# Attention over an image: chunk 0's softmax in two passes, with projections and turns of v in the main loop

### What does this kernel compute?

```python
t = einsum('bchw,oc->bohw', x, Wt) + bt
Q, V, K = t[:, :96], t[:, 96:192], t[:, 192:]      # each (B, 96, N)
score = einsum('bcq,bck->bqk', Q, K) / sqrt(96)
index = softmax(score, axis=1)                     # over q
out = einsum('bcq,bqk->bck', V, index)
y = einsum('bchw,oc->bohw', out, Wd) + bd + x
```

### Which lines change?

Chunk 0 becomes two passes: pass 0 over q tiles 0 to 7, pass 1 over q tiles 8 to 31, which makes nine passes (`PASSES`). The maximum of pass 0 comes from 8 products, that of pass 1 is joined over all 32. A DMA copies chunk 0's `k_hi` to a second place for the second set of maximum rows. The sums of pass 0 are kept in `acc_first`, multiplied by a factor exp(old maximum - new maximum) and added to those of pass 1. The tiles k2 to k7 and the turns of v2 to v7 go through `y_bank` at fixed tiles of the loop, and POOL makes the low halves of P for the 8 tiles of pass 0 from a float32 copy in SBUF (`p_full`). Smaller parts: the bias bound goes through the same turned statistics as the others, some memsets move between engines and places, and the statistics are turned before q3 and v7 are projected.

```diff
-    HELD = 5
-    FIRST_TILES = "v0 k0 v1 q0 v2 v3 q1 v4 v5 q2 v6 v7 q3".split()
-    V_TURN_EARLY = {2: 0, 4: 1, 6: 2}
+    FIRST_QB = 2
+    PASSES = [(0, 0, KT * FIRST_QB), (0, KT * FIRST_QB, QT)] + [(c, 0, QT) for c in range(1, CHUNKS)]
+    FROM_PSUM = 3
+    Y_AT = {(0, 0): ("k", 2), (0, 2): ("k", 3), (0, 4): ("k", 4), (0, 6): ("v", 2),
+            (1, 1): ("v", 3), (1, 5): ("v", 4), (1, 9): ("v", 5), (1, 13): ("v", 6), (1, 17): ("v", 7),
+            (1, 21): ("k", 5), (2, 5): ("k", 6), (2, 10): ("k", 7)}
+    WD_AT = (1, 19)
+    FACTOR_AT = (1, 3)
+    EARLY_MAXES = 4
...
+    JOIN_AT = [2 * (BASE[1] - BASE[0]) // 2 - 1] + [BASE[p + 1] - BASE[p] - 4 for p in range(1, LAST_PASS)]
+    POOL_LO = list(range(BASE[1]))
+    POOL_BEHIND = {("k", 2): [0], ("k", 3): [1, 2], ("k", 4): [3, 4], ("v", 2): [5, 6]}
...
+            sp.wait_ge(tile_hi_done, 1)
+            sp.dma_start(k_hi[0:L, pass_cols(1)], k_hi[0:L, pass_cols(0)]).then_inc(keys_again, 16)
             move_max_rows(0)
...
+            def pool_lo(g):
+                n = POOL_LO.index(g)
+                pool.wait_ge(p_done, g + 1)
+                nc.gpsimd.tensor_tensor(p_lo[:, g % P_RING, :], p_full[:, n % 2, :], p_hi[:, g % P_RING, :],
+                                        ALU.subtract).then_inc(pool_lo_done, 1)
...
-            for step, (kind, i) in enumerate(QK[HELD:]):
-                make_tile(kind, i)
-                if step < CHUNKS:
-                    for n in range(KT * step, KT * (step + 1)):
-                        max_product(0, n)
-                if step in V_TURN_EARLY:
-                    turn_v(V_TURN_EARLY[step])
+            make_tile("v", 7)
+            max_product(0, 0)
+            max_product(0, 1)
+            turn_v(0)
+            max_product(0, 2)
+            make_tile("q", 4)
+            max_product(0, 3)
+            max_product(0, 4)
+            make_tile("q", 5)
+            max_product(0, 5)
+            max_product(0, 6)
+            turn_v(1)
+            max_product(0, 7)
+            make_tile("q", 6)
+            max_product(1, 0)
+            max_product(1, 1)
+            make_tile("q", 7)
+            max_product(1, 2)
+            make_tile("k", 1)
+            max_product(1, 3)
+
+            for g0 in range(0, TILES, 2):
...
+                    lo_scores(g)
+                    hi_scores(g)
+                    for n in maxima_at(p, r)[0]:
+                        max_product(p + 1, n)
+                    if (p, r) in Y_AT:
+                        kind, i = Y_AT[p, r]
+                        if kind == "v":
+                            turn_v(i)
+                        else:
+                            make_tile(kind, i)
+                    for n in maxima_at(p, r)[1]:
+                        max_product(p + 1, n)
...
+                if g in POOL_LO:
+                    n = POOL_LO.index(g)
+                    if n >= 2:
+                        act.wait_ge(pool_lo_done, n - 1)
+                    full = p_full[:, n % 2, :]
+                else:
+                    full = s
+                nc.scalar.activation(full, s, ACT.Exp, bias=P_SHIFT, scale=exp_scale).then_inc(p_done, 1)
```

More of the change, by code:

```diff
@@ new lines, in attention_conv_kernel @@
+    BASE = [sum(end - first for _, first, end in PASSES[:p]) for p in range(len(PASSES) + 1)]
+    TILES = BASE[-1]
+    MAX_BASE = [b for b in BASE]
+    PASS_OF = [p for p, (_, first, end) in enumerate(PASSES) for _ in range(first, end)]
+    QK = [(name[0], int(name[1:])) for name in "k0 q0 q1 q2 q3 q4 q5 q6 q7 k1 k2 k3 k4 k5 k6 k7".split()]
+    FROM_PSUM = 3
+    TILE_BANK = {"k0": "s0", "q0": "s1", "q1": "s2", "q2": "a0", "q3": "a1", "q4": "a0", "q5": "a1", "q6": "a0",
+                 "q7": "a1"}
@@ new lines, in attention_conv_kernel @@
+    Y_USES = [(name[0], int(name[1:])) for name in "v0 v1 k1 k2 k3 k4 v2 v3 f0 v4 v5 v6 v7 k5 k6 k7".split()]
+    Y_AT = {(0, 0): ("k", 2), (0, 2): ("k", 3), (0, 4): ("k", 4), (0, 6): ("v", 2),
[4 more added lines that the diff above has]
+    EARLY_MAXES = 4
+    MAX_AT = []
+    for p in range(LAST_PASS):
+        pairs = (BASE[p + 1] - BASE[p]) // 2
+        first, end = (0, pairs - 1) if p == 0 else (1, pairs - 2)
+        start = EARLY_MAXES if p == 0 else 0
+        due = BASE[p + 2] - BASE[p + 1] - start
+        MAX_AT.append({2 * (first + i): range(start + i * due // (end - first), start + (i + 1) * due // (end - first))
+                       for i in range(end - first)})
@@ L249, in cols, with pass_cols, max_cols, tile_bank @@
             return slice(j * CHUNK, (j + 1) * CHUNK)
-        def wait_tile_free(eng, u):
-            if u < HELD:
+        def pass_cols(p):
+            return cols(p)
+        def max_cols(p):
+            return cols(0 if p <= 1 else p)
+        def tile_bank(kind, i):
+            name = f"{kind}{i}"
+            return by_name[TILE_BANK[name]] if name in TILE_BANK else y_bank
+        def wait_qk(eng, kind, i):
+            u = QK.index((kind, i))
+            if u < FROM_PSUM:
                 eng.wait_ge(tile_lo_done, u + 1)
             else:
[L256 to L262, removed]
-            else:
-                eng.wait_ge(copy_lo_done, u - HELD + 1)
+                eng.wait_ge(copy_lo_done, u - FROM_PSUM + 1)
+        def wait_s_free(eng, g):
+            if g in POOL_LO:
+                eng.wait_ge(p_done, g + 1)
+            else:
+                eng.wait_ge(p_lo_done, g + 1 - sum(h <= g for h in POOL_LO))
+        def wait_p_lo(eng, g):
+            if g in POOL_LO:
+                eng.wait_ge(pool_lo_done, POOL_LO.index(g) + 1)
+            else:
+                eng.wait_ge(p_lo_done, g + 1 - sum(h <= g for h in POOL_LO))
+        def wait_y_free(eng, kind, i):
+            at = Y_USES.index((kind, i))
+            if at == 0:
+                eng.wait_ge(scale_step, 3)
+            elif Y_USES[at - 1][0] == "v":
+                eng.wait_ge(v_copy_done, Y_USES[at - 1][1] + 1)
+            elif Y_USES[at - 1][0] == "f":
+                eng.wait_ge(factor_done, 1)
+            else:
+                eng.wait_ge(tile_copied, QK.index(Y_USES[at - 1]) - FROM_PSUM + 1)
         block = ctx.enter_context(nc.Block())
@@ L314, in _ @@
             nc.gpsimd.memset(stats[:, :], 0.0).then_inc(columns_set, 1)
+            pool.wait_ge(columns_set, 2)
+            nc.gpsimd.memset(x_lo[R:RB, :, 1, :].bitcast(F32), 1.0).then_inc(x_ones_set, 1)
+            for j in range(CHUNKS):
+                pool.wait_ge(x_hi_done, 2 * j + 1)
+                if j == 0:
+                    pool.wait_ge(x_ones_set, 1)
+                nc.gpsimd.tensor_tensor(x_lo[:, j, 0, :], x_stage[:, j, 0, :], x_hi[:, j, 0, :], ALU.subtract)\
+                    .then_inc(xa_lo_done, 1)
+            pool.wait_ge(xa_lo_done, CHUNKS)
             nc.gpsimd.memset(v_ops[:, :, L:L + 1], 1.0).then_inc(columns_set, 1)
@@ L338, in copied_v_lo @@
                                         ALU.subtract).then_inc(v_lo_done, 1)
-            for u in range(HELD, len(QK)):
+            copied_v_lo(0)
+            for u in range(FROM_PSUM, QK.index(("q", 6))):
                 copy_lo(u)
[L342 to L353, removed]
+            copied_v_lo(1)
+            for u in range(QK.index(("q", 6)), QK.index(("k", 1))):
+                copy_lo(u)
+            def pool_lo(g):
[3 more added lines that the diff above has]
+                                        ALU.subtract).then_inc(pool_lo_done, 1)
@@ new lines, in _ @@
+            for kind, i in Y_USES[2:Y_USES.index(("v", 7))]:
+                if kind == "f":
+                    continue
+                if (kind, i) in POOL_BEHIND:
+                    for g in POOL_BEHIND[kind, i]:
+                        pool_lo(g)
+                if kind == "v":
+                    copied_v_lo(i)
+                else:
+                    copy_lo(QK.index((kind, i)))
+                if (kind, i) == ("v", 2):
+                    pool_lo(POOL_LO[-1])
+                    for half in range(2):
+                        pool.wait_ge(acc_out[half], 1)
+                    nc.gpsimd.tensor_tensor(acc_first[:, :, 0:L], acc_first[:, :, 0:L], acc_first[:, :, L + 1:V2],
+                                            ALU.add).then_inc(first_joined, 1)
+                    pool.wait_ge(wd_landed, 16)
+                    pool.wait_ge(scale_step, V_POWER_KNOWN)
+                    nc.gpsimd.tensor_tensor(wd_in[0:L, :], wd_in[0:L, :], v_power[0:L, :].broadcast_to([L, C]),
+                                            ALU.mult).then_inc(wd_scaled, 1)
+                if (kind, i) == ("v", 5):
+                    pool.wait_ge(first_joined, 1)
+                    pool.wait_ge(factor_done, 1)
+                    nc.gpsimd.tensor_tensor(acc_first[:, :, 0:L + 1], acc_first[:, :, 0:L + 1],
+                                            first_factor[:, :].unsqueeze(2).broadcast_to([P, KT, L + 1]), ALU.mult)\
+                        .then_inc(first_joined, 1)
@@ L355, in _ @@
```

(220 more changed lines are left out.)

331 lines of the change are left out of this document (141 added, 190 removed).

### What did one profiled run look like?

One profiled execution on the slowest core, in us unless ns is written; L12 is line 12 of the kernel. 1 busy time (PEld: TensorE's weight loads), 2 busy tenths in 40 slices (PEclk: granted clock), 3 DMA queues, 4 the chain that ended last, 5 costly groups with the idle time before them and its releaser, 6 DMA issues.

```text
span 446.8 us, 10406 instructions; the slowest of 8 cores (442.9 to 446.8 us)
## 1 busy us (share of the span) xinstructions
PE 416.1 (93%) x3316; PEld 267.7 (60%) x3316; DVE 372.2 (83%) x633; ACT 314.9 (70%) x604; POOL 47.4 (11%) x51
## 2 busy tenths in 40 slices
PE   1967778999999999999999999999999999999996
PEld 0643334666666656666666666666666666666664
DVE  6965774899699978998899989997999799976655
ACT  3734456878877767777777677767777777778883
POOL 4622353011110001000100010001000000001000
PEclk9995898999999999999999999999999999999998
DMA  7800001000000011000200020002000110011201
GB/s 171 254 6 0 0 0 38 2 2 0 2 3 1 1 27 46 2 1 2 73 1 2 1 71 1 2 1 73 1 1 1 40 36 1 0 38 37 72 2 37
DMA packets 9014, 11.76 MB, mean 26 GB/s; under 512 B 3041, under 2 KB 4034, under 8 KB 8962
## 3 DMA queue, kind: packets, MB, share of 16 engines
q1 hardware_dynamic: 8674, 10.79, 8.6%
q10 hardware_dynamic: 288, 0.30, 0.4%
HBM read 7.92 MB, written 3.15 MB: 25 GB/s over the span
## 4 chain that ended last, share of the span: by engine, by line
PE 78%; DVE 7%; issue 5%; DMA 5%; SPq 3%; ACT 1%; DVEq 0%; ACTq 0%
PE acc_bank L473 26%; PE m_bank L379 13%; PE s_bank L453 11%; PE s_bank L447 11%; PE s_bank L448 11%; DMA k_hi<-max_rows 3%; DMA x_stage<-x_parts 2%; SPq L272 2%; DVE part_max L725 2%; DVE p_lo L838 1%; PE y_bank L507 1%; DVE x_part_max L747 1%; DVE y_sb L833 1%; SPq L278 1%; PE y_bank L434 1%
## 5 line engine op out<-in xcount | busy, mean ns | idle before, releaser
L653 ACT ACTIVATE p_hi<-s_bank 128x512 f16<-128x512 f32 x255 | 151.6, 594 | 88.8 <-PE s_bank L453 88.5
L838 DVE TENSOR_TENSOR p_lo<-s_bank,p_hi 128x512 f16<-128x512 f32 x255 | 174.7, 685 | 40.8 <-ACT s_bank L654 39.1
L725 DVE TENSOR_REDUCE part_max<-m_bank 128x1 f32<-128x512 f32 x256 | 169.9, 680 | 18.7 <-PE m_bank L379 18.0
L654 ACT ACTIVATE s_bank<-s_bank 128x512 f32<-128x512 f32 x255 | 152.5, 598 | 0.0
L473 PE MATMUL acc_bank<-v_ops,p_hi 128*128 128x193 f16 x1024 | 146.4, 247 | 0.0
L473 PE MATMUL acc_bank<-v_ops,p_lo 128*128 128x97 f16 x1024 | 140.5, 207 | 0.2 <-DVE p_lo L838 0.2
L473 PEld LDWEIGHTS acc_bank<-v_ops,p_lo 128*128 128x128 f16 x1024 | 99.2, 98 | 16.5 <-issue 4.7
L473 PEld LDWEIGHTS acc_bank<-v_ops,p_hi 128*128 128x128 f16 x1024 | 100.4, 98 | 13.5 <-issue 0.8
L379 PE MATMUL m_bank<-q_hi,k_hi 96*128 96x512 f16 x256 | 98.2, 389 | 6.7 <-DVE part_max L725 6.7
L453 PE MATMUL s_bank<-k_hi,q_hi 98*128 98x512 f16 x255 | 97.0, 381 | 3.1 <-DMA k_hi<-max_rows 2.6
L447 PE MATMUL s_bank<-k_lo,q_hi 96*128 96x512 f16 x255 | 96.8, 380 | 1.5 <-DVE p_lo L838 1.5
(11 more groups left out here) (150 smaller groups left out, 246.2 us busy)
## 6 DMA issues: line engine op xcount, KB each, us to landing
x_stage<-x_parts SPq DMA_DIRECT2D x16, 256.0 KB, 8.7
y_sb<-x SPq DMA_DIRECT2D x8, 384.0 KB, 3.5
y<-y_sb SPq DMA_DIRECT2D x14, 192.0 KB, 2.4
y<-y_sb SPq DMA_DIRECT2D x4, 96.0 KB, 1.9
w_in<-w_parts ACTq DMA_DIRECT2D x2, 144.0 KB, 4.5
k_hi<-max_rows SPq DMA_DIRECT2D x16, 1.0 KB, 2.0
w_in<-w_parts SPq DMA_DIRECT2D x1, 144.0 KB, 3.3
wd_in<-wd SPq DMA_DIRECT2D x1, 72.8 KB
```

Of the source, the lines that this page charges most:

```text
L653: nc.scalar.activation(p_hi[:, g % P_RING, :], s, ACT.Exp, bias=P_SHIFT, scale=scale)
L654: nc.scalar.activation(s, s, ACT.Exp, bias=P_SHIFT, scale=scale).then_inc(p_done, 1)
L725: nc.vector.tensor_reduce(part_max[:, kt, qb:qb + 1], m_bank[n % M_RING][:, :], axis=AX.X, op=ALU.max)\
L838: nc.vector.tensor_tensor(p_lo[:, g % P_RING, :], s_bank[g % S_RING][:, :], p_hi[:, g % P_RING, :], ALU.subtract).then_inc(p_lo_done, 1)
```

### How fast was the old version?

| | |
|---|---|
| median of 3 runs | 447.28 us (446.98 to 450.47) |
| profiled execution | 448.41 us, span 446.8 us, cores 442.9 to 446.8 us |
| PE busy | 416.1 us (93%) |
| DVE busy | 372.2 us (83%) |
| ACT busy | 314.9 us (70%) |
| POOL busy | 47.4 us (11%) |
| chain that ended last | PE 78%, DVE 7%, issue 5%, DMA 5% |

### What was predicted before the run?

The prediction took TensorE to bound the loop. Starting the first exponential 24.2 us earlier, less 13.8 us of work coming back inside the loop, gave a net 10.4 us and 436.5 us, between 429 and 443.

### Faster or slower?

Faster: a run takes 0.78% less time than it did.

Over 20 runs of each kernel, the changed kernel takes 445.13 us (median) and the kernel before 448.78 us. The ratio is 0.9922, with a 95% interval of 0.9906 to 0.9938: faster by 0.8%, or 3.5 us. The prediction said 436.5 us, between 429 and 443, and faster by over 1%.

The account below looks back on a forecast made before the run.

Parts of the forecast that it names:

- the source of the gain: Prologue: only waiting and slow clock are saved; the work moves into a loop that TensorE bounds; net 10.4 us.
- The start of the loop: End of the prologue: first exponential at 48.5 us instead of 72.73, 24.2 us earlier.
- 21 ScalarE passes: Prologue after the scales (32.96 us): ScalarE needs about 21 passes at 0.59 us pitch, some 12 us.
- What comes back in chunk 0: Inside the loop: 20 maximum products 4.4 us, k projections 1.17 each, one turn 0.4, extra pass boundary 2.0.
- VectorE adds little in pass 1: Pass 1: VectorE has 56 operations at 0.60 us pitch, 34 us in about 38, so it adds little.
- The projections of k6 and k7: Inside the loop: two of six k projections moved there, at 1.17 us each; all six 7.0 us.
- The six later chunk boundaries are 46.6 us apart and stay so: Loop after chunk 0: the spacing of the six later boundaries stays at 46.6 us, adding nothing.
- the strongest way to the other side: First passes: VectorE's maxima and POOL's queue starve the first by 8 us, VectorE-bound pass 1 adds 4; about 449 us.

### Why was the prediction wrong?

The prediction had the source of the gain right (waiting and slow clock of the prologue, with the moved work coming back in the loop), charged too little for what came back, and put the later boundaries at no change, which failed: 10.4 us were forecast, 3.5 came. In parts, with the profiles of both kernels read on the same core (core 2, where the whole gain is 1.8 us):

- **The start of the loop: right for the changed kernel.** The first exponential of the softmax was forecast at 48.5 us. It starts at 47.3 us, on the slowest core at 47.9. (The forecast counted 21 ScalarE passes up to there, though its own list gives 20; that is 0.6 us.) As a difference, 24.2 us, it holds for the slowest cores alone (72.7 to 47.9, 24.8 us). Core 2 of the kernel before starts at 69.8, as most of its cores do, and there the gain is 22.5 us.
- **What comes back in chunk 0: mis-sized by 3 us.** The work moved into the loop over chunk 0 (twenty maximum products, four k projections, a turn of v) and the boundary between its two passes had been summed to 11.5 us; the gain falls by 14.5 us between the first exponential and the copy of chunk 0's sums (22.5 to 8.0). The forecast said that VectorE adds little in pass 1. From 80 to 90 us, in pass 1, VectorE was busy for 9.89 of 10 us. When its maxima were reduced over only half the columns, the two passes became 1.8 and 1.7 us shorter. The forecast had spread VectorE's work over the whole of pass 1, while the maxima have to fit in 18 of its 24 tiles.
- **The projections of k6 and k7, made during chunk 1: right.** Forecast 2.3 us, measured 2.4 us in the first chunk that follows.
- **"The six later chunk boundaries are 46.6 us apart and stay so": the step that failed.** From the copy of chunk 0's sums to that of chunk 6's the changed kernel took 285.6 us instead of 279.7, and without k6 and k7 that is some 3.6 us more. The forecast put this term at nothing. The first high matmul of a chunk waits for two rows of maxima, which come by DMA with next to no slack (0.3 us of wait even where nothing disturbs them). At two boundaries they landed late, with waits of 2.1 and 1.0 us on the slowest core (1.9 and 1.5 on core 2) and a stretch of lower clock behind the longer one. In both places a block of instructions came in while the rows were under way. The kernel before had this at one boundary only (1.0 us on core 2). So the change altered the moment at which the blocks come in against the boundaries, though it did not touch the later boundaries themselves. When 48 waits that are met at once were put ahead of TensorE's first matmul, which moves the blocks and leaves the order of work as it was, the late boundary moved: the one with 2.1 us went to 0.3, and another, with an instruction block at 391.0 us now, went from 0.4 to 1.9. Over all cores of the seven profiled executions, all 72 pairs of rows that a block of the same queue met within 2.3 us of their issue landed late (2.9 to 5.4 us instead of 2.5).

The main cause of the measured outcome is thus that of the 22.5 us that the loop starts earlier, 14.5 are spent in chunk 0 and 2.4 on k6 and k7, work and waits that moved there, and 3.6 on rows of maxima that land late. The last part was shown by itself. With the maxima of the later chunks joined two tiles earlier, the changed kernel took 438.17 us (ratio to the kernel before 0.9747), and the kernel before with the same edit 444.98 us (0.9900). Between these two the change is worth 6.8 us instead of 3.5. So about 3.3 us of the missing 6.9 are the rows. The rest is of the size of the 3 us by which chunk 0's two passes ran over the sum.

POOL's part holds the gain up: with the low halves of the first pass back on VectorE the kernel took 453.85 us (1.0093). The prediction had named as the strongest way to the other side that VectorE's maxima and POOL's queue starve the two passes by 12 us. No engine waited for POOL in the first pass. VectorE did come to bind in both passes, but for some 3.5 us.

Two statements of the Trainium skill bear on this. "Runtime: NRT & Kernel Launch", section "Instruction fetch mechanics", says that an engine's instructions are refilled in blocks of 16 KiB, 256 instructions, through a DMA queue of the sequencer's own, and that the cost is mostly hidden. The trace agrees on the block (30 packets of the q8 queue, 0.49 MB). On the cost it agrees at most boundaries and differs at a few: a block that met the rows went with waits of 1.0 to 2.1 us instead of 0.3. "DMA: Bandwidth & Descriptors", section "Anatomy of one DMA — SWDGE (gpsimd) path", gives a transfer on the path through GpSimd a fixed cost of about 2.0 us. The rows here are issued by SyncE and not on that path; with 1.0 KB each they took 1.9 to 2.0 us to land where nothing met them.

### What carries over to other kernels?

A boundary where TensorE waits 0.3 us for a small transfer has no slack, and a change far away can turn it into a wait of 2 us: give such a transfer room (here two tiles, about 2.9 us) before measuring anything else, in both kernels that are compared. Work that was moved out of the prologue into the busy loop came back whole (14.5 us in chunk 0 where 11.5 had been summed), so what a restructuring saves is the idle and slow-clock time of the prologue, less what the loop's other engines are short of in the tiles where the work lands. Sum each engine over just those tiles, not over the whole pass.

### What did the hardware show that was not expected?

- A 16 KB instruction block at the moment of two 1 KB transfers went with up to 3.8 us from issue to landing instead of 1.9 to 2.0 in the changed kernel's slowest core, and with up to 4.8 us elsewhere. A block that had started up to 1 us before the issue went with no delay (the last row landed 2.5 us after it, as at an ordinary boundary).
- After TensorE had stood for 2.1 us, work from 253.5 us on ran at the lower clock (a 512-column matmul took 0.61 instead of 0.38 us; granted clock 0.76 and 0.67 in two windows of 3 us). The wait of 1.3 us at the entry of pass 1 was followed by windows with a clock of 1.00. At the fourth boundary a wait of 1.7 us (core 5) was followed by 0.59 and one of 1.6 us (core 0) by 1.00.
- Joining the maxima two tiles earlier shortened each ordinary chunk by some 0.5 us (46.5 to 46.0), although the wait that it removed shows as 0.3 us.
